# Mamba's skip term on GpSimd and VectorE instead of TensorE, and the carried part scaled on ScalarE

**Profiler page.** The page is one execution under the profiler, slowest core; times in us unless marked ns, Lnnn a source line. Parts: engine busy times, 40 slices in busy tenths (PEclk is TensorE's granted clock), DMA queues, the critical chain, the costliest instruction groups (busy, mean ns, idle before and its releaser), DMA issues. The chain is left out here.

```text
span 1485.0 us, 32389 instructions
## 1 busy us (share of the span) xinstructions
PE 1277.5 (86%) x8731; PEld 1078.7 (73%) x8732; DVE 982.1 (66%) x3071; ACT 842.9 (57%) x2127; POOL 780.1 (53%) x1209
## 2 busy tenths in 40 slices
PE   4479999999776789999999999989868999998950
PEld 3469999999544566666667777657647999998950
DVE  6824564777557778888888778898516645555642
ACT  4336666666454556666667776556435666665620
POOL 0777277167354555445454333345661474774745
PEclk9999999999888899999999999999889999999985
DMA  9933344244100000000000000010001333442452
GB/s 349 354 97 113 86 124 122 81 111 122 42 15 15 10 6 15 1 1 1 1 1 1 1 1 1 2 59 10 36 27 60 92 117 101 121 123 84 120 156 69
DMA packets 120224, 105.77 MB, mean 71 GB/s; under 512 B 13584, under 2 KB 107792, under 8 KB 119568
## 3 DMA queue, kind: packets, MB, share of 16 engines
q1 hardware_dynamic: 103696, 70.49, 15.4%
q0 software_dynamic: 16384, 33.59, 7.7%
HBM read 49.50 MB, written 54.53 MB: 70 GB/s over the span
## 5 line engine op out<-in xcount | busy, mean ns | idle before, releaser
L462 POOL DMA_INDIRECT arena<-ys,pos x256 | 245.5, 959 | 201.5 <-DMA ys<-arena 125.4
L450 POOL DMA_INDIRECT xs<-arena,pos x256 | 247.6, 967 | 161.9 <-DVE pos L1557 84.9
L1060 PE MATMUL bank<-arena 128*128 128x128 f32 x2432 | 299.3, 277 | 2.1 <-ACT arena L678 2.1
L1085 PE MATMUL bank<-W,arena 128*128 x2432 | 298.5, 276 | 1.8 <-DVE arena L1606 1.8
L1060 PEld LDWEIGHTS bank<-arena 128*128 128x128 f32 x2432 | 286.2, 193 | 3.4 <-ACT arena L678 3.4
L1085 PEld LDWEIGHTS bank<-W,arena 128*128 128x128 f32 x2432 | 285.3, 193 | 2.3 <-issue 2.3
L1606 DVE TENSOR_SCALAR arena<-bank,arena 128x128 f32<-128x128 f32 x608 | 171.1, 344 | 155.8 <-PE bank L1060 109.4
L687 ACT ACTIVATE arena<-W 128x516 f32 x304 | 177.2, 641 | 62.7 <-ACT arena L693 37.2
L693 ACT ACTIVATE arena<-bank,arena 128x128 f32<-128x128 f32 x608 | 173.0, 375 | 2.5 <-PE bank L1060 2.5
L678 ACT ACTIVATE arena<-bank 128x256 f32<-128x256 f32 (+1 forms) x152 | 62.2, 409 | 177.1 <-PE bank L1044 146.3
L1626 DVE TENSOR_TENSOR arena<-bank,B 128x128 f32<-128x128 f32 x304 | 73.8, 284 | 68.4 <-PE bank L1085 62.6
(11 more groups left out here) (265 smaller groups left out, 2385.0 us busy)
## 6 DMA issues: line engine op xcount, KB each, us to landing
arena<-xs SPq DMA_DIRECT2D x152, 128.0 KB
ys<-arena SPq DMA_DIRECT2D x152, 128.0 KB
W<-w2p SPq DMA_DIRECT2D x2, 2048.0 KB
xs<-arena SPq DMA_DIRECT2D x1, 4096.0 KB, 27.8
xs<-arena,pos POOLq DMA_INDIRECT x256, 2.4
arena<-ys,pos POOLq DMA_INDIRECT x256, 2.5
out<-X SPq DMA_DIRECT2D x8, 512.0 KB, 5.4
xs<-arena SPq DMA_DIRECT2D x1, 3584.0 KB, 35.7
```

The lines of the kernel that those rows point to most:

```text
L450: pool.indirect_dma_start(out=xs[c], out_offset=bass.IndirectOffsetOnAxis(ap=pos[g][:, w, t:t + 1], axis=0), in_=xn_tile(c, t), in_offset= ...
L462: pool.indirect_dma_start(out=rows[:, w, :], out_offset=None, in_=ys[c], in_offset=bass.IndirectOffsetOnAxis(ap=pos[c % GROUPS][:, w, t:t ...
L1060: last = pe.matmul(psHid[par][a][:, h * P:(h + 1) * P], w1c[2 * r + a][:, h * P:(h + 1) * P], xT[par][:, a * P:(a + 1) * P], start=True, s ...
L1085: last = pe.matmul(psOut[par][:, a * P:(a + 1) * P], Hh[par][:, h, a * P:(a + 1) * P], W2[:, ds(e[a], 1), h, :], start=(h == 0), stop=(h = ...
```

**Timings so far.**

| what | value |
|---|---|
| median of 3 runs | 1488.7 us (1487.14 to 1489.39) |
| time of the profiled execution | 1486.78 us |
| its span in the trace | 1485.0 us |
| TensorE matmul busy | 1277.5 us, 86% |
| VectorE busy | 982.1 us, 66% |
| ScalarE busy | 842.9 us, 57% |
| GpSimd busy | 780.1 us, 53% |

**Task.**

```python
def mamba2(u, ...):
    z, xBC, dt = ...                       # one projection, split
    xBC = silu(conv(xBC))
    x, Bm, Cm = xBC[..., :256], xBC[..., 256:384], xBC[..., 384:]
    dt = softplus(dt + dt_bias);  A = -exp(A_log)
    xh = x.reshape(b, l, 4, 64)
    y = ssd(xh * dt[..., None], A * dt, Bm, Cm, CHUNK)   # Y_diag + Y_off
    # Y_diag: within a chunk;  Y_off = C @ carried state, scaled per token and head
    y = y + D_param[None, None, :, None] * xh            # the skip term
    y = rmsnorm(y.reshape(b, l, 256) * silu(z), ssm_norm_w)
    return y @ out_proj_w.T
x = x + 0.5 * ffn(layernorm(x))
x = x + attn(layernorm(x))                 # mamba2, then the gated MLP
x = x + 0.5 * ffn(layernorm(x))
```

**Change tried.** GpSimd multiplies the transposed `x` of each chunk, already in SBUF, by `D` repeated over 128 partitions, into `XK`. ScalarE scales the carried part out of PSUM into `YA`, head by head. VectorE adds `YA`, `XK` and the within-chunk part. The two skip matmuls of a chunk are gone. `XK` and `YA` lie in the tile `B2`, which is loaded again before the second experts. VectorE computes the first chunk's output after the carried state, not before it.

```diff
+        B2F = B2[:, :, :].rearrange("p e c -> p (e c)")
+        XK, YA = ([B2F[:, i:i + 256] for i in (j, j + 256)] for j in (0, 512))
+        def scaled(I):
+            return I - (I + SEQ // P - 1) // (SEQ // P)
...
# SyncE, before the second experts
+                            sp.wait_ge(m_gy, QT * QUADS)
+                            sp.dma_start(B2[:, :, :], b2p).then_inc(s_w1, DMAS)
                             sp.wait_ge(m_s, QT * QUADS)
...
# GpSimd
+            def skip_term(k, i):
+                I = QT * k + i
+                hold(m_xt, I + 1)
+                hold(m_gy, I - 1)
+                pool.tensor_tensor(XK[i % 2], XT[i % 2][:, 0:256], DG[:, :, :].rearrange("p b c -> p (b c)"), ALU.mult
+                                   ).then_inc(m_xk, 1)
...
                 if back2:
                     norm_h(k - 2, u)
+                if now:
+                    skip_term(k, 0)
+                    skip_term(k, 1)
...
                 if back2:
                     residual(k - 2, u)
+                if now:
+                    skip_term(k, 2)
...
                     decay(k + 1, v, 1)
+                if now:
+                    skip_term(k, 3)
+                if ahead:
                     decay(k + 1, v, 2)
...
# ScalarE
                 wait(act, m_st, I - 1)
+                wait(act, m_xk, I - 1)
...
+            def scale_y(k, u, i):
+                I = QT * k + i
+                if u == 0 and i == 0:
+                    return
+                act.wait_ge(m_y, I + 1)
+                wait(act, m_gy, I - 1)
+                for h in range(HEADS):
+                    last = act.activation(YA[i % 2][:, h * HD:(h + 1) * HD], psY[:, 256 + h * HD:256 + (h + 1) * HD],
+                                          ACT.Copy, scale=E3[u][:, 4 * i + h:4 * i + h + 1])
+                last.then_inc(m_ya, 1)
...
                     xt_(k, 1)
+                    scale_y(k, u, 0)
...
                     xt_(k, 2)
+                    scale_y(k, u, 1)
...
                     tap(n, v, 2)
+                if now:
+                    scale_y(k, u, 2)
                 if back2:
                     gate(k - 2, 0)
...
                     conv_silu(n, v, 3)
+                if now:
+                    scale_y(k, u, 3)
                 if back2:
                     gate(k - 2, 3)
...
# TensorE
-            def skip_term(k, u, i):
-                if i == 0:
-                    pe.wait_ge(m_xc, QT * k + QT)
-                wait(pe, m_gy, QT * k + i)
-                for b in range(2):
-                    pe.matmul(psY[:, b * P:(b + 1) * P], XC[u][:, b, i * P:(i + 1) * P], DG[:, b, :],
-                              start=(b == 0), stop=False)
...
                 pe.wait_ge(m_mt, I + 1)
+                wait(pe, m_gy, I)
+                wait(pe, m_ya, scaled(I))
                 for h in range(HEADS):
                     last = pe.matmul(psY[:, h * HD:(h + 1) * HD], MT[i % 2][:, h, :], XD[i % 2][:, h * HD:(h + 1) * HD],
-                                     start=False, stop=(h == HEADS - 1))
+                                     start=(h == 0), stop=(h == HEADS - 1))
...
# VectorE
                 y = psY[:, 0:256]
+                dve.wait_ge(m_xk, I + 1)
                 if not (u == 0 and i == 0):
-                    link(dve.tensor_tensor(heads(YY), heads(psY[:, 256:512]), bc(E3[u][:, 4 * i:4 * i + 4], HD), ALU.mult))
+                    dve.wait_ge(m_ya, scaled(I + 1))
+                    link(dve.tensor_tensor(YY, YA[i % 2], XK[i % 2], ALU.add))
                     link(dve.tensor_tensor(YY, YY, y, ALU.add))
-                    y = YY
+                else:
+                    link(dve.tensor_tensor(YY, XK[i % 2], y, ALU.add))
+                y = YY
...
                 if now:
-                    output(k, u, 0)
                     weigh_d(k, u, 1)
                     state(k, u, 0)
+                    output(k, u, 0)
                     mask(k, 1)
```

More of the change, by code:

```diff
@@ L309, in macaron @@
          m_nw, m_h, m_hn, m_hT, m_ht, m_ga, m_up, m_sg, m_at, m_dn, m_xh, m_fx, m_set, m_sqh, m_alog, m_diag, m_wT,
-         m_wt, m_fold, m_cw, m_hist, m_tap) = (
+         m_wt, m_fold, m_cw, m_hist, m_tap, m_dcol, m_dset, m_xk, m_ya) = (
             sem("m_" + n) for n in
             ("un unT ut ip xr z sz cvd cvp xc va ee rd da col c3 e3 sl tx r xt cm ex xd xw mt y st s u gy gt gc o sq seed"
-             " nw h hn hT ht ga up sg at dn xh fx set sqh alog diag wT wt fold cw hist tap").split())
+             " nw h hn hT ht ga up sg at dn xh fx set sqh alog diag wT wt fold cw hist tap dcol dset xk ya").split())
         block = ctx.enter_context(nc.Block())
@@ L621, in _ @@
                     pool.wait_ge(m_set, 1)
+                    pool.wait_ge(m_dset, 1)
+                    pool.wait_ge(rows_ready, PAIR0[GROUPS])
                     for k in range(-1, QUADS + 2):
@@ L966, in _ @@
                     act.activation(CW[:, :, :].rearrange("p t c -> p (t c)"), psO[:, :], ACT.Copy).then_inc(m_cw, 1)
+                    act.wait_ge(m_dcol, 1)
+                    act.activation(DG[:, :, :].rearrange("p b c -> p (b c)"), psS[:, 0:256], ACT.Copy).then_inc(m_dset, 1)
                 first_weights(GROUPS * f)
@@ L1138, in fold @@
                           ).then_inc(m_fold, 1)
+                pe.matmul(psS[:, 0:256], ONE, DG[:, :, :].rearrange("p b c -> p (b c)"), start=True, stop=True
+                          ).then_inc(m_dcol, 1)
             def turn_un(k):
@@ L1305, in step @@
                 if now:
-                    skip_term(k, u, 0)
                     chunk_a(k, u, 0)
@@ L1333, in step @@
                     chunk_a(k, u, 2)
-                    skip_term(k, u, 1)
                 if ahead:
@@ L1367, in step @@
                     states(k, 2)
-                    skip_term(k, u, 2)
                     turn_g(k, 0)
@@ L1382, in step @@
                     up_b(k - 2, 1)
-                if now:
-                    skip_term(k, u, 3)
                 if early:
@@ L1419, in _ @@
                     pe.wait_ge(m_fx, QUADS)
-                pe.wait_ge(s_w1, DMAS * (3 + f))
+                pe.wait_ge(s_w1, DMAS * (3 + 2 * f))
                 for g in range(GROUPS):
@@ L2031, in _ @@
                     route(1)
-                if f == 0:
-                    dve.wait_ge(s_w1, DMAS * 3)
+                dve.wait_ge(s_w1, DMAS * (3 + 2 * f))
                 for g in range(GROUPS):
```

**Forecast.** The prediction took TensorE to set the pace in the Mamba stage: 39 us removed, less 10 for slower VectorE operations and 16 for waits, leaves 13 us, so 1476 us, 8 times in 10 between 1458 and 1498.

**Outcome.** The kernel now needs 3.1% more time.

The changed kernel takes 1537.06 us in the median (1535.64 to 1539.54, 4 runs), against 1489.05 us (1487.14 to 1491.54, 4 runs) for the kernel before on the same chips: a ratio of 1.0314, 95% interval 1.0292 to 1.0336, or 48 us slower. The span of the profiled execution grew by 48.7 us, from 1485.0 to 1533.7.

A forecast was written before the change was run, and what follows sets the result against it.

The forecast's parts named there:

- The skip matmuls' 39.4 us of busy time are nearly all saved: Mamba stage, TensorE: removing two skip matmuls a chunk saves about 39 us if TensorE alone sets the end.
- one stretch of 100 us: Mamba stage, 700 to 800 us: TensorE busy 96.94 us, VectorE 82.01, one step some 37 us.
- VectorE's waits for the scaling cost 16 us: Mamba steps: VectorE waits for ScalarE's in-order scaling; 1 us a step not absorbed by VectorE's slack, 16 us.
- the place that was named: Second chunk's output: VectorE, free at 878.66, would start near 880.5 after ScalarE's copy and scaling, 1.8 us later.
- the 50 us estimated: ScalarE's added busy time: four scalings a chunk in 56 chunks, 222 ns each, 50 us in all.
- VectorE's operations slow down beside the product, 10 us: VectorE beside GpSimd's product in each chunk: operations take longer, 0.2 us a chunk allowed, 10 us.
- The way to the other side: VectorE's waits, 58 us, pass 46 to TensorE's next chunk; with 10 more, 56 against 39: about 1506 us; slower 0.24.

**Why the prediction was wrong.**

The forecast was 1476 us and faster; 1537 us came. It was a sum of three terms, 39 us saved less 10 and 16 us of cost, and all three were mis-sized in the same direction. The main cause of the slowdown is that the work moved off TensorE was worth some 8 us there, while its two replacements cost about 30 us (the scaling on ScalarE) and 27 us (the product on GpSimd). From the changed kernel's 1537.1 us, taking away both at once brought the kernel to 1478.0 us, the scaling alone to 1507.4 and the product alone to 1510.1. The clock's part, below, lies within these costs and is not added to them.

- *The skip matmuls' 39.4 us of busy time are nearly all saved, as TensorE is busy 97% of the middle stage.* This was the largest miss. With the matmuls left out of the kernel before and nothing put in their place, the kernel took 1479.4 us, 8 us less than the kernel before (5 to 12 by the interval). Matmuls overlap, so their busy time is not what they add. In the trace before, the four records of one skip term show 0.61 us, but the next instruction starts 0.45 us after them:

```profile
629.50 0.61 PE L1219 MATMUL bank<-DG,arena 128*128 128x128 f32 x4
...
629.95 0.49 PE L1208 MATMUL bank<-CST,arena 128*128 128x128 f32 x3
```

  That makes 29 us for 64 chunks, and at full clock a step of the middle without them was indeed about 1.5 us shorter. In the first four of the sixteen steps nothing was gained. The forecast took one stretch of 100 us for the whole stage, but from 440 to 600 us TensorE was busy for 128 of 160 us only. Without the skip matmuls it was busy there just as long, while the granted clock went from 0.91 to 0.86. How much of that is other engines setting the length and how much the clock is not shown. In two later steps the clock fell behind idle times of TensorE, and they came out 2.3 to 2.4 us longer than before. The 97% was also no sign that VectorE had slack: beside it VectorE was busy 82%, in a chain in which each engine waits for the other several times a step. (The forecast's step of 37 us was 38.6 to 38.8 us in that stretch.)
- *VectorE's waits for the scaling cost 16 us.* The wait was found in the place that was named: in one step read closely the second chunk's output waits 0.92 us, less than the 1.8 us forecast, and VectorE's waits for the scaling add up to 16.4 us. But without the scaling the kernel was 30 us faster. The forecast took VectorE's wait for the whole price. What it left out is what stands behind VectorE: TensorE's state product, the matmul that feeds the carried state, and the clock. In the Mamba stage TensorE waited ahead of that matmul for 7.8 us in the kernel before, 36.5 in the changed one and 13.2 without the scaling, and without the scaling the granted clock of 700 to 900 us was 1.00 again, for 0.98. The cost lies in steps 4 to 14, the eleven that follow the first four: they took 467.7 us in the changed kernel, 441.4 without the scaling and 440.1 in the kernel before. ScalarE's busy time rose by 44 us, near the 50 us estimated, and was not the point.
- *VectorE's operations slow down beside the product, 10 us.* Right in kind, too small (and the 0.2 us a chunk that it allowed make 13 us over 64 chunks, not 10). VectorE's busy time, said to hardly move, rose by 26 us, from 982.1 to 1008.1. Without the product it was 987.8 us, and the kernel 27 us faster. The product was taken for half of a 1041 ns operation, 520 ns. It took 718 ns at best and 815 in the mean. The product is not the whole of VectorE's slowing: its weighing for the output meant 435 ns before, 609 in the changed kernel and still 531 without the product. The Trainium skill says in "SBUF — State Buffer", section "Who interferes with whom", that a VectorE operation with two SBUF inputs contends with a GpSimd one that reads SBUF, and that the order of issue decides which of the two is blocked. The trace agrees: the weighing, with two SBUF inputs, started 0.04 us behind a product and took 0.97 us, and an operation with an input from PSUM kept its 0.42 beside one. The forecast also did not read GpSimd's program to its end, where the last product stands behind 24 scatters (VectorE waited 20.6 us, and the part behind the start of the last step grew by 5.6).
- *The clock was not in the sum.* It was 1.00 from 600 to 900 us before, and taken as given. In one step of the changed kernel TensorE idled 2.34 us ahead of a state product, and the chunk's matmuls behind it took 1.94 us for 1.00. Added up over the five groups of matmuls behind it, that step lost 3.5 us to the clock (0.94 + 0.52 + 0.89 + 0.90 + 0.29), of 4.8 us by which it was longer. With 96 needless matmuls put into that gap the clock stayed up (1.00 from 600 to 700 us, where it was 0.93) and the kernel took 1522.8 us, 14 us less. The Trainium skill tells in "TensorE: Matmul & The Clock Gate", section "HAM oscillation — how this bites in real kernels", of waits for a DMA, 3 to 5 us each in its example, that throttle the array again and again and let the next work start at the low clock. The trace agrees in kind, with VectorE in the place of the DMA, and differs in size: 2.34 us stood before a fall here, while 2.67 us two steps later did not bring one.
- *The way to the other side* that the forecast named, waits of VectorE reaching TensorE's next chunk, was the right mechanism, with 1506 us. It kept the full 39 us of saving, and with the measured 8 us in its place it would have said 1537. That the figure agrees is in part chance, as it counted 10 us for the product and had no clock.

What stays open: how the 30 us of the scaling split between VectorE's wait, the later work on ScalarE and the clock was not measured apart, nor how many of the 14 us of the clock belong to the scaling and how many to the product. What the later place of the first chunk's output costs is not shown either. With the output back in its old place the changed kernel took 1528.6 us, 8 us less, but by the ratios to the kernel before it is 3 us and within the noise. Without the two replacements there is no sign of a cost: with neither of them, but with the later place, the kernel took 1478.0 us, and the kernel before with the skip matmuls alone left out 1479.4.

**What to carry to other kernels.**

Before work is taken off the busiest engine, read what its rows add by the distance between starts, not by their busy time, and look in each stage at which engine it waits for: where it trades waits with a second engine, the saving shrinks and a delay of the second can cost more than itself (16 us of VectorE's waits and 30 us of time here). Read more than one stretch of a stage, since its first steps can have another limit than its middle. A replacement on an engine with room still costs the hop (the in-order queue of the new engine) and its neighbours' slowing. And on TensorE an idle time of two microseconds can cost more than itself, so a shorter program there is not always a faster one.

**What the runs showed of the hardware that was not expected.**

- 96 extra matmuls, 1.5 us a step, made the kernel 14 us faster, by filling idle time ahead of which the clock was at its full level and behind which it was at half (granted clock of 600 to 700 us: 0.93 without, 1.00 with).
- Idle times of 2.34 to 2.76 us stood before such a fall in the changed kernel. In the kernel before without the skip matmuls shorter ones did, in two parts with 0.9 us of matmuls between them (0.78 and 1.76 us in one step, 0.44 and 1.38 in another, granted clock 0.92 over each step), while 0.63 us and 0.98 us at the same place left it at 1.00. Not every long one brought it down: in later steps of the changed kernel idle times of 2.67 and 1.81 us did not.
- A GpSimd product of two SBUF tiles of 256 columns took 718 to 1185 ns, not half of the 1041 ns that a 512-column one with a broadcast input took in the mean.
- ScalarE's four scalings of 64 columns have durations of about 320 ns each, but overlap: in the step read here four in a row take 0.93 to 0.95 us.
